# Row scores of the first quad by halves of the keys, with three queues issuing its stacks

**Profile.** The page is one execution under the profiler, slowest core; times in us unless marked ns, Lnnn a source line. Parts: engine busy times, 40 slices in busy tenths (PEclk is TensorE's granted clock), DMA queues, the critical chain, the costliest instruction groups (busy, mean ns, idle before and its releaser), DMA issues.

```text
span 1795.7 us, 27223 instructions
## 1 busy us (share of the span) xinstructions
PE 1705.5 (95%) x8930; PEld 870.5 (48%) x8931; DVE 1245.9 (69%) x2382; ACT 939.2 (52%) x1871; POOL 547.5 (30%) x743
## 2 busy tenths in 40 slices
PE   6999999999999999999998999988999999989998
PEld 3233243333423333322364799544646474646995
DVE  5888888888798878888265434666675867764334
ACT  1377767777677766777732233245363637323331
POOL 3123112321113112100414376112525160634761
PEclk8799999999999999999999999898999999999999
DMA  2222213102222110220412222400000000043226
GB/s 97 54 33 37 36 36 60 29 15 30 60 37 36 37 30 8 36 37 2 158 60 92 76 92 88 132 18 1 1 7 1 6 1 24 1 165 105 91 88 203
DMA packets 68367, 95.14 MB, mean 53 GB/s; under 512 B 11514, under 2 KB 53371, under 8 KB 67996
## 3 DMA queue, kind: packets, MB, share of 16 engines
q1 hardware_dynamic: 58994, 71.85, 16.2%
q0 software_dynamic: 7488, 20.46, 3.7%
q10 hardware_dynamic: 1770, 1.33, 0.2%
HBM read 44.13 MB, written 22.81 MB: 37 GB/s over the span
## 4 chain that ended last, share of the span: by engine, by line
PE 77%; POOL 7%; issue 6%; DVE 5%; ACT 2%; DMA 1%; SPq 1%; DVEq 0%; POOLq 0%; ACTq 0%
PE ps L1160 14%; PE ps L1133 14%; PE ps L1148 12%; PE ps L1388 4%; PE ps L1480 3%; PE ps L1113 3%; PE ps L1470 3%; PE ps L1340 3%; PE ps L1294 3%; PE ps L1299 2%; POOL experts_y L719 2%; PE ps L1398 2%; POOL XR L714 2%; POOL G L764 1%; PE ps L1258 1%
## 5 line engine op out<-in xcount | busy, mean ns | idle before, releaser
L1648 DVE TENSOR_REDUCE MX<-ps 128x1 f32<-128x512 f32 x1024 | 644.8, 684 | 62.2 <-PE ps L1133 54.8
L873 ACT ACTIVATE PB<-ps 128x512 f32<-128x512 f32 x1024 | 543.7, 599 | 221.9 <-PE ps L1148 221.1
L1133 PE MATMUL ps<-KS,QS 96*128 96x512 bf16 x1024 | 400.1, 392 | 5.5 <-DVE MX L1648 3.2
L1148 PE MATMUL ps<-QS,KS 99*128 99x512 bf16 x1024 | 346.7, 380 | 2.3 <-ACT PB L873 2.3
L1160 PE MATMUL ps<-PB,VQ 128*32 128x512 f32 x2048 | 273.5, 605 | 0.1
L1133 PEld LDWEIGHTS ps<-KS,QS 96*128 96x128 bf16 x1024 | 99.2, 97 | 309.0 <-DVE MX L1648 240.4
L1148 PEld LDWEIGHTS ps<-QS,KS 99*128 99x128 bf16 x1024 | 99.6, 98 | 125.3 <-ACT PB L873 56.2
L1388 PE MATMUL ps<-XRT,WT 128*128 128x128 f32 x1248 | 153.7, 277 | 3.2 <-DVE WT L1888 3.2
L1388 PEld LDWEIGHTS ps<-XRT,WT 128*128 128x128 f32 x1248 | 147.1, 193 | 3.7 <-issue 2.1
L714 POOL DMA_INDIRECT XR<-experts_x,IDX x78 | 80.1, 1027 | 84.7 <-PE ps L1379 66.9
L1894 DVE TENSOR_TENSOR HT<-ps,SGR 128x256 f32<-128x256 f32 x78 | 33.1, 425 | 96.6 <-ACT SGR L953 96.6
(11 more groups left out here) (249 smaller groups left out, 2509.2 us busy)
## 6 DMA issues: line engine op xcount, KB each, us to landing
QS<-HML SPq DMA_DIRECT2D x192, 64.0 KB, 2.7
KS<-HML SPq DMA_DIRECT2D x90, 128.0 KB, 4.6
ARENA<-in_w_gu SPq DMA_DIRECT2D x16, 512.0 KB, 6.8
experts_x<-XS SPq DMA_DIRECT2D x16, 512.0 KB, 2.9
XS<-experts_y SPq DMA_DIRECT2D x16, 512.0 KB, 5.1
XIN<-in_x SPq DMA_DIRECT2D x16, 256.0 KB, 3.9
X<-in_x SPq DMA_DIRECT2D x4, 1024.0 KB, 10.0
WD<-in_w_down SPq DMA_DIRECT2D x2, 2048.0 KB, 9.0
```

Source lines behind the costliest of these rows:

```text
L873: act.activation(PB[:, ks % 2, m, :], ps[:, (step * QH + m) % SCORE_BANKS, :], ACT.Exp, scale=float(HD) ** -0.5).then_inc(exp_done, 1)
L1133: pe.matmul(ps[:, ROW_BANK + unit % ROW_BANKS, :], QS[0:ROWS, q % STACKS, half, m, qt * P:(qt + 1) * P], KS[0:ROWS, q % STACKS, m, kh * HA ...
L1148: pe.matmul(ps[:, n % SCORE_BANKS, :], KS[0:SROWS, slot, m, kt * P:(kt + 1) * P], QS[0:SROWS, slot, half, m, :], start=True, stop=True).th ...
L1648: dve.tensor_reduce(MX[:, g % 2, n:n + 1], ps[:, ROW_BANK + unit % ROW_BANKS, :], AX.X, ALU.max).then_inc(max_taken, 1)
```

**Old kernel.**

| what | value |
|---|---|
| time, median of 3 runs | 1790.37 us (1787.8 to 1790.6) |
| the profiled execution's own time | 1797.4 us |
| its span | 1795.7 us |
| PE busy in the span | 1705.5 us (95%) |
| DVE, ACT, POOL busy | 1245.9, 939.2, 547.5 us |
| the chain that ended last, by engine | PE 77%, POOL 7%, issue 6%, DVE 5%, ACT 2% |
| first row score starts | 32.40 us |
| pair maxima of the first half | 54.54 us |
| first score of the main loop starts | 63.70 us |

**Reference program.**

```python
x = L0_attn_a_query                                   # (4, 1024, 256) f32
x = x + attention(layernorm(x))                       # 16 heads of 16; batch folded into heads as below
x = x + ffn(layernorm(x))                             # 8 experts, top-1 routing, plus a shared expert
x = x + ssd(layernorm(x))                             # state-space block with a convolution of 4 taps
x = x + ffn(layernorm(x))                             # the same ffn again

def attention(query):                                 # key and value arguments are not used
    mixed = (x @ Wqkv.T).reshape(sq, b, nh, 3, hn)    # x: (sq * b, h)
    q, k, v = mixed[..., 0, :], mixed[..., 1, :], mixed[..., 2, :]    # each to (b * nh, sq, hn)
    attn = softmax(einsum('gqd,gkd->gqk', q, k) / sqrt(hn))
    ctx = einsum('gqk,gkd->gqd', attn, v)
    return ctx @ Wproj.T + bproj                      # after a permutation of the rows
```

**Change tried.** The six transfers of a half are ordered by the part that they read, so that each can go as soon as its part is written. SyncE issues the first half of the keys, the second half, and the second half of the queries; GpSimd issues the three transfers of the first half of the queries that read the high part, ScalarE the three that read the other parts. Row scores of the first half are made in another order, the 16 units of the first 512 keys and then the 16 of the second, and the second half of the keys is waited for only before the seventeenth. The last V projection follows the unit at place 4 and the second quad's two projections follow the units at places 9 and 14. ScalarE, not VectorE, copies V out of PSUM, and VectorE's remainders of the second quad come after the maxima at places 17 and 21. The uses of the shared bank are renumbered.

```diff
--- before.py
+++ after.py
@@ -168,7 +168,9 @@
     return sorted(uses, key=lambda use: use[0])
 
 
-FIRST_MAX_USE, FIRST_USES = 8, 9
+FIRST_MAX_USE, FIRST_USES = 4, 5
+BY_KEY_HALVES = [2 * i for i in range(MAX_UNITS // 2)] + [2 * i + 1 for i in range(MAX_UNITS // 2)]
+PROJECT_AFTER, FIRST_REMAINDERS = (4, 9, 14), (17, 21)
 USES = []
 for quad in range(QUADS):
     for at, job, arg in shared_bank_uses(quad):
@@ -382,7 +384,7 @@
         qk_ready, hi_done, mid_done, split_done = sem("qk_ready"), sem("hi_done"), sem("mid_done"), sem("split_done")
         stack_ready = [sem(f"stack_ready{j}") for j in range(NQ)]
         late_queries = [sem(f"late_queries{j}") for j in range(NQ)]
-        first_keys = sem("first_keys")
+        first_keys, first_queries = sem("first_keys"), sem("first_queries")
         v_ready, vq_ready = sem("v_ready"), sem("vq_ready")
         max_scored, max_taken, nm_red, nmT_ready = sem("max_scored"), sem("max_taken"), sem("nm_red"), sem("nmT_ready")
         nm_step = sem("nm_step")
@@ -441,6 +443,19 @@
                 for k in range(PAIRS):
                     sp.dma_start(XIN[:, 2 * k:2 * k + 2, :], x_tiles[ds(b, 1), :, 2 * k:2 * k + 2, :].rearrange("o p i c -> (o p) i c")).then_inc(x_in[k], 16)
 
+            def first_stacks():
+
+                for half in range(2):
+                    cols = slice(half * HALF, (half + 1) * HALF)
+                    for part, ready in ((0, hi_done), (1, mid_done), (2, split_done)):
+                        sp.wait_ge(ready, half + 1)
+                        for r in range(PARTS):
+                            if K_PART[r] == part:
+                                sp.dma_start(KS[HD * r:HD * r + HD, 0, :, cols], HML[P // 2:P, part, cols]).then_inc(stack_ready[0] if half else first_keys, 16)
+                for r in range(PARTS):
+                    sp.dma_start(QS[HD * r:HD * r + HD, 0, 1, :, :].rearrange("d m t -> d (m t)"),
+                                 HML[0:P // 2, Q_PART[r], HALF:2 * HALF]).then_inc(late_queries[0], 16)
+
             def load_stacks(j, n):
 
                 slot = (n - 1) % STACKS
@@ -450,10 +465,7 @@
                     for r in range(PARTS):
 
                         rows = slice(HD * r, HD * r + HD)
-                        if n == 1:
-                            cols = slice(half * HALF, (half + 1) * HALF)
-                            sp.dma_start(KS[rows, slot, :, cols], HML[P // 2:P, K_PART[r], cols]).then_inc(stack_ready[j] if half else first_keys, 16)
-                        elif half:
+                        if half:
                             sp.dma_start(KS[rows, slot, :, :].rearrange("d m t -> d (m t)"), HML[P // 2:P, K_PART[r], :]).then_inc(stack_ready[j], 16)
                     for r in range(PARTS):
 
@@ -468,7 +480,7 @@
                 sp.dma_start(QS[ROWS:SROWS, q % STACKS, half, :, :].rearrange("r m t -> r (m t)"), NMS[:, :]).then_inc(nm_loaded[q % NQ], 16)
 
             load_x(0)
-            load_stacks(0, 1)
+            first_stacks()
             load_stacks(1, 2)
             load_maxima(0)
 
@@ -603,6 +615,12 @@
             for k in range(PAIRS):
                 first_norm_scale(0, k)
 
+            pool.wait_ge(hi_done, 1)
+            for r in range(PARTS):
+                if Q_PART[r] == 0:
+                    pool.dma_start(QS[HD * r:HD * r + HD, 0, 0, :, :].rearrange("d m t -> d (m t)"),
+                                   HML[0:P // 2, 0, 0:HALF]).then_inc(first_queries, 16)
+            pool.sem_inc(stack_ready[0], 16 * PARTS)
             pool.sem_inc(tr_out, 2)
             pool.sem_inc(tr_ready, 2)
             for two in (silu_done, hs_done, sh_added, xrT_out, gu_ready, h_done, y_ready, y_out,
@@ -643,10 +661,10 @@
                 pool.wait_ge(nm_step, 4 * g + 3)
                 pool.tensor_tensor(NMP[:, 2, :], NR[:, :], NMP[:, 1, :], ALU.subtract).then_inc(nm_step, 1)
 
-            pool.wait_ge(misc_free, 6)
+            pool.wait_ge(tr0_out, PAIRS + 4)
             values(0, 0)
-            split(1, 0, 6)
-            split(1, 1, 7)
+            split(1, 0, 2)
+            split(1, 1, 3)
             pool.memset(ones[:, :], 1.0).then_inc(tri_ready, 1)
             pool.wait_ge(tri_ready, 1)
             for tri, op, sign in ((tri_le, ALU.is_ge, 1), (tri_lt, ALU.is_gt, 1), (tri_gt, ALU.is_gt, -1)):
@@ -850,9 +868,18 @@
                     high_part(0, None, 0, 7)
             act.wait_ge(qk_ready, 2)
             high_part(0, None, 1, 6)
+            act.wait_ge(split_done, 1)
+            for r in range(PARTS):
+                if Q_PART[r] > 0:
+                    act.dma_start(QS[HD * r:HD * r + HD, 0, 0, :, :].rearrange("d m t -> d (m t)"),
+                                  HML[0:P // 2, Q_PART[r], 0:HALF]).then_inc(first_keys, 16)
+            for g in range(4):
+                act.wait_ge(v_ready, g + 1)
+                act.activation(VS[:, 2 * g:2 * g + 2, :], ps[:, g % 3, :].rearrange("p (t c) -> p t c", t=2), ACT.Copy).then_inc(tr0_out, 1)
             for half in range(2):
                 act.wait_ge(qk_ready, 3 + half)
-                act.wait_ge(first_keys, 16 * PARTS)
+                act.wait_ge(first_keys, 16 * (PARTS + 3))
+                act.wait_ge(first_queries, 16 * 3)
                 high_part(0, DMAS, half, 7 - half)
 
             def context_out(q, half):
@@ -1123,11 +1150,11 @@
                                        start=(kt == 0), stop=(kt == KT - 1))
                 mm.then_inc(v_ready, 1)
 
-            def row_scores(g, n):
+            def row_scores(g, n, at=None):
 
                 q, half = divmod(g, 2)
                 m, qt, kh = n // TB, n // 2 % (TB // 2), n % 2
-                unit = g * MAX_UNITS + n
+                unit = g * MAX_UNITS + (n if at is None else at)
                 if unit >= ROW_BANKS:
                     pe.wait_ge(max_taken, unit - ROW_BANKS + 1)
                 pe.matmul(ps[:, ROW_BANK + unit % ROW_BANKS, :], QS[0:ROWS, q % STACKS, half, m, qt * P:(qt + 1) * P],
@@ -1183,14 +1210,20 @@
                     mm.then_inc(tr0_ready, 1)
             pe.wait_ge(tr0_out, PAIRS)
             project_qk(0, 0, 1, 0, 6)
-            for g in range(4):
-                project_v(0, g, 3 if g == 3 else 0, g % 3)
-            for half in range(2):
-                project_qk(0, 1, half, 1 + half, 7 - half)
-            pe.wait_ge(stack_ready[0], 16 * STACK_DMAS)
-            pe.wait_ge(first_keys, 16 * PARTS)
-            for n in range(MAX_UNITS):
-                row_scores(0, n)
+            for g in range(3):
+                project_v(0, g, 0, g)
+            pe.wait_ge(first_keys, 16 * (PARTS + 3))
+            pe.wait_ge(first_queries, 16 * 3)
+            for at, n in enumerate(BY_KEY_HALVES):
+                if at == MAX_UNITS // 2:
+                    pe.wait_ge(stack_ready[0], 16 * STACK_DMAS)
+                row_scores(0, n, at)
+                if at == PROJECT_AFTER[0]:
+                    pe.wait_ge(tr0_out, PAIRS + 1)
+                    project_v(0, 3, 0, 0)
+                if at in PROJECT_AFTER[1:]:
+                    half = PROJECT_AFTER.index(at) - 1
+                    project_qk(0, 1, half, 1 + half, 7 - half)
             pe.wait_ge(late_queries[0], 16 * PARTS)
             pe.wait_ge(ident_bf_ready, 1)
             transpose_maxima(0, FIRST_MAX_USE)
@@ -1636,12 +1669,11 @@
 
             def values_out(b, g, bank=7):
                 dve.wait_ge(v_ready, b * 4 + g + 1)
-                if not (isinstance(b, int) and b == 0):
-                    dve.wait_ge(vq_ready, b * NQ)
+                dve.wait_ge(vq_ready, b * NQ)
                 dve.tensor_copy(VS[:, 2 * g:2 * g + 2, :], ps[:, bank, :].rearrange("p (t c) -> p t c", t=2)).then_inc(misc_free, 1)
 
-            def row_max(g, n):
-                unit = g * MAX_UNITS + n
+            def row_max(g, n, at=None):
+                unit = g * MAX_UNITS + (n if at is None else at)
                 dve.wait_ge(max_scored, unit + 1)
                 if n == 0 and g > 1:
                     dve.wait_ge(nm_red, g - 1)
@@ -1667,12 +1699,11 @@
             for half in range(2):
                 remainder(0, half, 7 - half)
                 first_split(half)
-            for g in range(4):
-                values_out(0, g, g % 3)
-            for n in range(MAX_UNITS):
-                row_max(0, n)
-                if n in (4, 8):
-                    remainder(1, n // 4 - 1, 8 - n // 4)
+            for at, n in enumerate(BY_KEY_HALVES):
+                row_max(0, n, at)
+                if at in FIRST_REMAINDERS:
+                    half = FIRST_REMAINDERS.index(at)
+                    remainder(1, half, 7 - half)
             pair_maxima(0)
             for n in range(EARLY_UNITS):
                 row_max(1, n)
```

**After the run.** New time over old: 0.9983, so close to no change.

The changed kernel takes 1788.06 us (median of 20, 1785.98 to 1789.78), the kernel before 1790.42 us (median of 20, 1787.6 to 1793.59). The medians are 2.4 us apart; the ratio of the two sets is 0.9983 (0.9976 to 0.9991), which is 3.0 us less (1.6 to 4.3). So the kernel is faster by 0.17%, and faster by over 0.2% was forecast as the likeliest. The profiled execution took 1788.57 us.

What follows compares the result with a forecast made beforehand. In the prologue TensorE waits for the stacks of queries and keys, then VectorE's maxima set the pace. An earlier start of 7.2 us plus 0.8 of saved wait, less 3.6 of gaps, leaves 4.4: 1785.8 us, range 1782.5 to 1789.5.

Steps and rivals of the forecast that it cites:

- faster by over 0.2%: Whole kernel: the outcome given the highest chance, 0.62, against 0.31 for within 0.2% and 0.07 for slower by over 0.2%.
- The landing: Prologue, ScalarE's three transfers of queries: landing of about 2.5 us, in by 25.0 us, first row score near 25.2 us.
- nine transfers: Prologue: row scores begin with half of keys and queries, nine transfers in their way for eighteen on one queue.
- Gaps of VectorE: Prologue maxima: three projections between row scores open gaps, about 0.6 us each at full clock, 2.4 at half, 3.6 in all.
- VectorE's first remainder of the second quad: Prologue: VectorE no longer waits 0.8 us for it, bringing the gain to 8.0 us in all.
- The lead: Prologue: first score 7.2 us earlier, 8.0 with the saved wait, less 3.6 of gaps, so 4.4 us remain.
- All that follows shifts as one: Behind the prologue's row scores: pair maxima, twelve more row scores and the main loop keep the 4.4 us.
- The load of the maxima: Prologue, behind the second stacks: this load has some 4 us of slack.

**Why the prediction was right in its range and its lead, and where it was wrong.**

**Main cause.** The kernel takes 3.0 us less because the row scores of the prologue start earlier, first because they wait for twelve transfers of stacks and no longer for eighteen, and second because the transfers are ordered by the part that they read, so that SyncE begins to issue sooner. Counted from ScalarE's copy of the first high bf16 part, the first thing that a stack is made of (its row in the kernel before, and then in the changed one), SyncE's first issue came after 2.54 us before and after 0.63 us now, and the first row score after 16.06 and 10.20 us.

```profile
16.34 0.60 ACT L841 ACTIVATE HML<-ps 128x512 bf16<-128x512 f32 x1 [3.17 <-PE ps L1113]
```

```profile
16.47 0.60 ACT L859 ACTIVATE HML<-ps 128x512 bf16<-128x512 f32 x1 [3.10 <-PE ps L1140]
```

With all stacks issued by SyncE alone, in the new order and with twelve awaited, the first row score came after 10.34 us and the main loop started at 59.06 us, against 63.70 before and 59.25 in the changed kernel. These 5.7 us are the 1.9 of the earlier first issue and 3.8 for six issues fewer. With three queues and all eighteen awaited the first row score came after 12.17 us and the main loop started at 62.42, so 3.2 of the 4.45 us at the main loop go with the shorter wait. No run put back the order alone, so its 1.9 us are read from traces; nor did one put back the V copies on VectorE or its remainders at their earlier places. With the projections put back ahead of the row scores the main loop started at 60.27 us, so running them between the row scores is worth 1.0 us there, or 1.4 when measured against the changed kernel cut after attention, whose prologue is the same code (both counted from the first high part).

The second and third queue add little once the wait is shorter: 0.14 us of the first row score, or 1.0 when measured against that cut kernel, which reached its first row score after 9.34 us. They do save issue time. The last awaited transfer was issued 4.9 us behind the first high part and with SyncE alone 7.7. But it landed after 5.26 us in place of 2.6, which gives the saving back.

**The landing, and twelve transfers, not nine.** The prediction counted nine transfers in the way of the row scores. The kernel waits for nine on one semaphore and for three on another. The miscount in itself cost nothing, as the last to land was one of ScalarE's three, which the prediction had as the path. What failed is its time to landing, put at 2.5 us: ScalarE's three took 4.1, 4.5 and 5.3 us, and the first row score came at 26.67 us and not at 25.2.

```profile
L874 ACTq DMA_DIRECT2D QS<-HML x3: 665/717/944, 19.9 to 21.4; - x3
...
DMA to landing us min/median/max: 4.1/4.5/5.3
```

In the kernel before, SyncE's transfers of keys took 2.5 to 2.7 us, at a DMA share of 0.30; three queues drove it to 1.06 for 128 GB/s in place of 104. The Trainium skill, page "DMA: Bandwidth & Descriptors", section "Issuing engines are not separate DMA queues", states that DMAs begun by ScalarE, SyncE or GpSimd run on the same 16 DMA engines and interleave, and that issuing from several only saves issue time; this trace agrees, with landings of up to 5.26 us. The section calls that issue time usually small beside the transfer. Here it isn't: 18 issues at 0.64 us are 11.5 us, against 2.6 us of landing. With the six keys that are needed last held back until the twelve had landed, ScalarE's slowest transfer still took 4.4 us, so most of the longer landing comes from the twelve themselves. The first row score came 8.93 us behind the first high part, 0.4 to 1.3 us sooner than without the hold; the main loop started at 57.53 us, and the kernel took 1785.8 us against 1789.99 for the kernel before (ratio 0.9959 to 0.9981, which overlaps the changed kernel's 0.9976 to 0.9991).

**Gaps of VectorE.** The prediction had two of the three projections at full clock and one at half, 3.6 us of gaps. All three ran at full clock (1.72 or 1.73 us each in the chain of waits) and each opened a gap of 0.63 or 0.64 us: 1.9 us. VectorE's first remainder of the second quad waited 0.79 us for ScalarE in the kernel before and came without a wait in the changed one, as forecast:

```profile
36.70 0.69 DVE L1626 TENSOR_TENSOR R<-ps,HML 128x512 f32<-128x512 f32 x1 [0.79 <-ACT HML L841]
```

```profile
40.04 0.68 DVE L1659 TENSOR_TENSOR R<-ps,HML 128x512 f32<-128x512 f32 x1
```

The form was right, the clock was not: with the projections between the row scores TensorE was granted 1.00 from 30 to 40 us, where the kernel before fell to 0.50 from 35 us on. With the projections put back ahead of the row scores the clock was 0.50 from 35 to 40 us too. A gap at half clock costs nearly the 2.4 us that were forecast: with all eighteen transfers awaited the clock fell to 0.50 for three us, the projection in them took 3.16 us and its gap was 2.08.

**The lead.** The sum was 7.2 us of earlier start and 0.8 of a wait less, minus 3.6 of gaps. The traces have 5.7, 0.8 and 1.9. A first row score 1.5 us later than forecast and 1.7 us less of gaps cancel: the main loop was forecast 4.4 us earlier and began 4.45 us earlier. That the sum came out is therefore luck: neither of its two large terms was right.

**All that follows shifts as one.** The load of the maxima, for which some 4 us of slack were forecast, was issued 2.4 us late behind the second stacks (54.76 us, its data written by 52.37) and did not hold the main loop. The shift as one held to the end of attention: 4.4 us in the two profiles, and 4.58 us (899.41 against 903.99) when both kernels were cut there and timed. It was not shown to the end of the kernel, where 3.0 us (1.6 to 4.3) are measured and 4.4 was forecast (which from 1790.37 us gives 1785.97; the prediction says 1785.8). The measured 1788.06 us lies in the range of 1782.5 to 1789.5, but the likeliest outcome, faster by over 0.2%, missed. From the last weighted value to the end, six profiled executions of the whole kernel (both kernels and four variants of the prologue, with the same code in this part) took 902.3 to 909.8 us. The longest was the one whose rows the forecast was read from. Its granted clock was 0.95 between 960 and 1060 us, where the other five had 0.97 to 1.00, and 0.978 in the mean against 0.983 to 0.986; its 1797.4 us lie above all 20 executions of the kernel before (1787.6 to 1793.59). Whether an earlier start makes those stages longer on average, or whether 20 executions of each only drew it so, stays open.

**What to carry to other kernels.**

Count what the first consumer really waits for, and when the first issue can start, before adding queues. Here these two brought nearly all of the earlier start; three queues had the last awaited transfer issued 2.8 us sooner, and it took 2.7 us longer to land. Holding back the transfers that are needed later was worth 0.4 to 1.3 us of the start. Work put between the steps of a paced engine cost little here (0.63 or 0.64 us for 1.7 us of work), as the buffers ahead of that engine nearly covered it and TensorE's clock stayed up. A gain of some microseconds in front of long, varying stages is judged at a mark close behind it, or with the rest cut off.

**What the runs showed of the hardware.**

- Time to landing of a 64 KB copy inside the core: 2.5 to 2.7 us when SyncE alone issues one every 0.64 us (kernel before). In the changed kernel, where three queues issue at once, it was 2.8 to 4.7 us for SyncE's copies of keys and 4.1 to 5.3 us for ScalarE's, while the rate rose from 104 to 128 GB/s only.
- ScalarE's slowest copy took 4.8 to 5.3 us to land in four executions with three queues and nothing held back, so a difference of half a microsecond between two traces is no effect by itself.
- GpSimd's three copies took 3.1 to 3.5 us to land, less than ScalarE's, which were issued 2.5 us later. They also went out in fewer packets (96 for 0.20 MB against 240), so what made them faster is open.
- TensorE's clock: after 3.87 us of idle ahead of the row scores it was 0.69 between 30 and 35 us; with 1.62 us of idle there (the changed kernel) or 2.04 (one queue) it stayed at 1.00 up to 40 us. With no idle there, but no projections between the row scores either, it was 0.50 from 35 to 40 us.
